# Un-normalised rows in the dispatch, biases added by TensorE, and a shorter routing pipeline

## The diff under test

The stream tile gets rows of 134 numbers, 128 of the residual stream and six for the routing (token, first expert, weight, weight difference, rstd, and minus mean times rstd), and the stores send these rows straight from the stream. The separate tile `norm_x` goes, and so does the pass that wrote it (`normalise2`, on VectorE in the first layer, on GpSimd in the second). The router's matrix has its column means subtracted in setup, so that the logits of raw rows need only be scaled by rstd (`take`). The experts normalise each row tile on ScalarE three steps ahead (`normalise`). The two passes that added a bias to the stream (`bias_values`, `bias_out`, on GpSimd) go; the biases are split into three bfloat16 rows in setup and enter the sums of TensorE as one more matmul. The logits and ranks of the first layer move from the bank of the projections to one of the transposes' banks. The order within each engine's step changes; `divide` and the routing steps come earlier, relative to the quad that they belong to.

The core of the diff:

```diff
-ROW = D + 4
+ROW = D + 6
...
@@ first_layer, gpsimd
             def root2(c):
                 u = c % 2
                 pool.wait_ge(moments2, c + 1)
-                nc.gpsimd.tensor_scalar(rstd2[u][:, :], mom2[u][:, :, 1], EPS, None, ALU.add).then_inc(part_rooted2, 1)
...
+                nc.gpsimd.tensor_tensor(rows[:, :, D + 4], root_in2[u][:, 0, :], k.const[:, C_ROOT:C_TOKEN].to_broadcast([P, BATCH]),
+                                        ALU.pow).then_inc(part_rooted2, 1)
+                pool.wait_ge(part_rooted2, 2 * c + 2)
+                nc.gpsimd.tensor_tensor(rows[:, :, D + 5], root_in2[u][:, 1, :], rows[:, :, D + 4], ALU.mult).then_inc(rooted2, 1)
-
-            def bias_values(c):
...
             for p in range(-4, 2 * QUADS + 6):
                 c = p // 2
+                if p % 2 == 0 and 0 <= c - 2 < QUADS:
+                    root2(c - 2)
                 if 0 <= p - 2 < PAIRS:
                     residual(p - 2)
-                if p % 2 == 0:
-                    for t in range((c - 3) * BATCH, (c - 3) * BATCH + 2):
+                if p % 2:
+                    for t in range((c - 2) * BATCH, (c - 2) * BATCH + 2):
                         if 0 <= t < TILES:
                             dispatch(t)
...
@@ first_layer, vector
+            def take(c):
+
+                dve.wait_ge(logits, c + 1)
+                dve.wait_ge(rooted2, c + 1)
+                scale = k.stream[:, c * BATCH:(c + 1) * BATCH, D + 4:D + 5]
+                nc.vector.tensor_tensor(logit[:, :, :], psP[1][:, 0:BATCH * EXPERTS].rearrange("p (t e) -> p t e", e=EXPERTS),
+                                        scale.to_broadcast([P, BATCH, EXPERTS]), ALU.mult).then_inc(taken, 1)
...
                 if here:
                     peak(p, 0)
                     shift(p, 0)
-                if 0 <= p - 2 < PAIRS:
-                    divide(p - 2)
-                if even and 0 <= c - 3 < QUADS:
-                    weigh(c - 3)
-                    spots(c - 3)
                 if even and 0 <= c - 2 < QUADS:
-                    normalise2(c - 2)
+                    take(c - 2)
+                if not even and 0 <= c - 2 < QUADS:
+                    spot_ranks(c - 2)
+                    weigh(c - 2)
+                    find_places(c - 2)
                 if here:
                     peak(p, 1)
                     shift(p, 1)
+                if 0 <= p - 1 < PAIRS:
+                    divide(p - 1)
+                if even and 0 <= c - 2 < QUADS:
+                    route(c - 2)
+                    count(c - 2)
...
@@ second_layer, gpsimd
-            for c in range(-3, QUADS + 7):
+            for c in range(-3, QUADS + 5):
+                if 0 <= c - 3 < QUADS:
+                    root2(c - 3)
+                if 0 <= c - 5 < QUADS:
+                    dispatch((c - 5) * BATCH + 2)
+                    dispatch((c - 5) * BATCH + 3)
                 if 0 <= c + 3 < QUADS:
                     root1(c + 3)
-                if 0 <= c + 2 < QUADS:
-                    bias_out(c + 2)
-                for t in range((c - 6) * BATCH, (c - 6) * BATCH + 2):
-                    if 0 <= t < TILES:
-                        dispatch(t)
-                if 0 <= c - 3 < QUADS:
-                    root2(c - 3)
-                    normalise2(c - 3)
-                for t in range((c - 6) * BATCH + 2, (c - 6) * BATCH + 4):
-                    if 0 <= t < TILES:
-                        dispatch(t)
+                if 0 <= c - 4 < QUADS:
+                    dispatch((c - 4) * BATCH)
+                    dispatch((c - 4) * BATCH + 1)
...
@@ second_layer, scalar
+                if 0 <= c - 4 < QUADS:
+                    rise_gap(c - 4)
                 if here:
                     rise_up(c, 0)
                 if behind:
                     out_side(c - 1, 0)
-                if 0 <= c - 5 < QUADS:
-                    rise_gap(c - 5)
...
@@ experts, scalar
+            def normalise(n, s):
+                row = rows[s % 4]
+                act.wait_ge(loaded[s % 4], (n - s % 4) * 4 + 16)
+                nc.scalar.activation(row[:, 0:D], row[:, 0:D], ACT.Identity, bias=row[:, D + 5:D + 6], scale=row[:, D + 4:D + 5])\
+                    .then_inc(normed.sem, 1)
...
                     crossed.wait(act, m)
                     nc.scalar.activation(hidT[u][:, :], psH[:, :], ACT.Copy).then_inc(crossed_copied.sem, 1)
+                if s + 3 < STEPS:
+                    normalise(n + 3, s + 3)
```

More of the change, by code:

```diff
@@ L167, in allocate @@
     k.cols = sb("cols", [P, 4])
-    k.rows = sb("rows", [P, 2, D])
+    k.offset = [sb("offset_a", [P, D], BF16), sb("offset_b", [P, D], BF16)]
     k.wgu = sb("wgu", [P, EXPERTS, 2, 2, HIDDEN], F32R)
@@ L189, in setup @@
         spread = sb("spread", [P, P])
+        rows = sb("rows", [P, 2, D])
+        wr = sb("wr", [P, EXPERTS])
+        even = sb("even", [P, P])
+        part = ctx.enter_context(nc.sbuf_tensor("setup_part", [P, 3, 2, D], BF16))
+        rest = sb("rest", [P, 2, 2, D])
         spare = sb("spare", [P, SPARE, ROW])
@@ L192, in setup @@
         first = [(raw[:, :, :], d.w_split.rearrange("w c f -> c w f")), (cols[:, :], d.cols), (k.const[:, :], d.const[:, :]),
[L193 to L196, removed]
+                 (k.wout[:, :], d.wout), (wr[:, :], d.wr)]
+        first += [(rows[:, r, :], d.rows[r:r + 1, :].to_broadcast([P, D])) for r in range(2)]
+        fixed = [(k.stream[:, :, 0:D], d.x.rearrange("(t p) c -> p t c", p=P)), (k.wv[0][:, :], d.wv)]
+        psF, psB, psE = k.bank[0], k.bank[1], k.bank[2]
         @block.sync
@@ L218, in _ @@
             last.then_inc(folded, 1)
+            pe.wait_ge(evened, 1)
+            nc.tensor.matmul(psE[:, 0:EXPERTS], even[:, :], wr[:, :], start=True, stop=True).then_inc(summed, 1)
             pe.wait_ge(bias_spread, 1)
@@ L224, in _ @@
             nc.vector.memset(k.ones[:, :], 1.0)
[L226 to L229, removed]
+            nc.vector.memset(even[:, :], 1.0 / D).then_inc(evened, 1)
+            for empty in (k.tails, spare):
+                nc.vector.memset(empty[:, :, 0:D], 0.0)
+                nc.vector.memset(empty[:, :, D + 1], -1.0)
+                last = nc.vector.memset(empty[:, :, D + 2:ROW], 0.0)
             last.then_inc(staged, 1)
+            for offset in k.offset:
+                nc.vector.memset(offset[:, :], 0.0)
             dve.wait_ge(weighed, 16 * len(first))
@@ L254, in _ @@
                                   psF[:, 2 * D:3 * D].rearrange("p (i g e) -> p g i e", g=4, e=HD))
+            dve.wait_ge(summed, 1)
+            nc.vector.tensor_tensor(k.wr[:, :], wr[:, :], psE[:, 0:EXPERTS], ALU.subtract)
             dve.wait_ge(bias_folded, 1)
-            nc.vector.tensor_tensor(k.rows[:, 1, :], k.rows[:, 1, :], psB[:, P:2 * P], ALU.add)
+            nc.vector.tensor_tensor(rows[:, 1, :], rows[:, 1, :], psB[:, P:2 * P], ALU.add).then_inc(parted, 1)
+            dve.wait_ge(parted, 1)
+            nc.vector.tensor_copy(part[:, 0, :, :], rows[:, :, :]).then_inc(parted, 1)
+            dve.wait_ge(parted, 2)
+            nc.vector.tensor_tensor(rest[:, 0, :, :], rows[:, :, :], part[:, 0, :, :], ALU.subtract).then_inc(parted, 1)
+            dve.wait_ge(parted, 3)
+            nc.vector.tensor_copy(part[:, 1, :, :], rest[:, 0, :, :]).then_inc(parted, 1)
+            dve.wait_ge(parted, 4)
+            nc.vector.tensor_tensor(rest[:, 1, :, :], rest[:, 0, :, :], part[:, 1, :, :], ALU.subtract).then_inc(parted, 1)
+            dve.wait_ge(parted, 5)
+            nc.vector.tensor_copy(part[:, 2, :, :], rest[:, 1, :, :]).then_inc(parted, 1)
+            dve.wait_ge(parted, 6)
+            for layer, offset in enumerate(k.offset):
+                for j in range(3):
+                    nc.vector.tensor_copy(offset[32 * j:32 * j + 1, :], part[32 * j:32 * j + 1, j, layer, :])
 def crossed(ap, n, tiles):
@@ L328, in first_layer @@
             ("stats", [P, BATCH, 6]), ("mom", [P, BATCH, 2]), ("root_in", [P, 2, BATCH]), ("rstd", [P, BATCH]), ("nmr", [P, BATCH])))
-        stats2, mom2, rstd2 = (two(x, s) for x, s in (
-            ("stats2", [P, BATCH, 6]), ("mom2", [P, BATCH, 2]), ("rstd2", [P, BATCH])))
+        stats2, mom2, root_in2 = (two(x, s) for x, s in (
+            ("stats2", [P, BATCH, 6]), ("mom2", [P, BATCH, 2]), ("root_in2", [P, 2, BATCH])))
         norm = sb("norm", [P, BATCH, D])
@@ L369, in keep @@
                 sp.dma_start(d.kept[c * TB:(c + 1) * TB, :].rearrange("(t p) c -> p t c", p=P),
-                             k.stream[:, c * BATCH:(c + 1) * BATCH, :]).then_inc(kept, 16)
-            for p in range(-2, 2 * QUADS + 4):
+                             k.stream[:, c * BATCH:(c + 1) * BATCH, 0:D]).then_inc(kept, 16)
+            for s in range(4):
+                weight(s)
+            for p in range(2 * QUADS + 4):
                 c = p // 2
[L374 to L380, removed]
+                if 2 * p + 4 < 2 * EXPERTS:
+                    weight(2 * p + 4)
```

(72 more changed lines are left out.)

291 lines of the change are left out of this document (129 added, 162 removed).

## The computation

```python
x = x + attn_a(_layernorm(x), Wq, bq, Wk, bk, Wv, bv)            # 16 heads of 8, blocks of 64 tokens
x = x + ffn(_layernorm(x), Wr, Wg, Wu, Wd)                       # 8 experts, top 2
x = x + attn_b(_layernorm(x), w_tor, b_tor, in_proj_w, ..., out_w, out_b)  # blocks of 16 sequences
x = x + ffn(_layernorm(x), Wr, Wg, Wu, Wd)

def ffn(x):
    logits = x @ Wr
    top_vals, top_idx = top_k(logits, 2)
    combine = sum(softmax(top_vals) * one_hot(top_idx))
    h = silu(x @ Wg[e]) * (x @ Wu[e])
    return sum over e of combine[e] * (h @ Wd[e]) / sqrt(12)
```

## Where the time went without the edit

| what | value |
|---|---|
| median of 3 runs | 1024.33 us |
| the profiled execution | 1021.76 us |
| its span, first to last instruction | 1019.9 us |
| mean granted TensorE clock | 0.846 |
| TensorE busy | 740.5 us (73%) |
| VectorE busy | 516.6 us (51%) |
| ScalarE busy | 474.6 us (47%) |
| GpSimd busy | 396.5 us (39%) |

### Profiler output for the unedited kernel

How to read it: one execution, slowest core, us unless ns; L and a number is a source line. 1 busy time by engine, 2 the same in 40 slices (tenths; PEclk the granted TensorE clock), 3 DMA queues, 4 the chain that set the end, 5 groups by cost and what they waited for, 6 DMA issues and landing times. The chain is left out here.

```text
span 1019.9 us, 26881 instructions
## 1 busy us (share of the span) xinstructions
PE 740.5 (73%) x8764; PEld 604.6 (59%) x8765; DVE 516.6 (51%) x1810; ACT 474.6 (47%) x876; POOL 396.5 (39%) x458
## 2 busy tenths in 40 slices
PE   1688887872199999999067887854205999999950
PEld 0365555552088888888035675654204888888840
DVE  3477656565155555555252665434402555555524
ACT  0698557550055555554047895521003555555520
POOL 1233656457323333333331154356770333333320
PEclk9999769765599999999658999766557999999985
DMA  7002212121111111111231100000121111111107
GB/s 200 1 13 74 67 37 60 61 64 53 55 40 47 47 47 47 47 47 40 84 118 33 25 3 12 19 27 25 42 71 29 47 49 47 47 46 48 47 22 247
DMA packets 54045, 54.51 MB, mean 53 GB/s; under 512 B 8272, under 2 KB 43472, under 8 KB 53968
## 3 DMA queue, kind: packets, MB, share of 16 engines
q1 hardware_dynamic: 42608, 32.19, 11.5%
q0 software_dynamic: 8704, 18.11, 5.5%
q10 hardware_dynamic: 2656, 3.15, 0.9%
HBM read 29.51 MB, written 23.90 MB: 52 GB/s over the span
## 5 line engine op out<-in xcount | busy, mean ns | idle before, releaser
L1581 POOL DMA_INDIRECT expert_out<-moe_b_out,moe_b_place x72 | 69.1, 960 | 152.5 <-DVE moe_b_out L1716 152.5
L1581 POOL DMA_INDIRECT expert_out<-moe_a_out,moe_a_place x72 | 68.9, 957 | 153.1 <-DVE moe_a_out L1716 153.1
L1613 PE MATMUL wide<-wgu,moe_a_hi 128*128 x288 | 96.9, 417 | 0.5 <-issue 0.5
L1613 PE MATMUL wide<-wgu,moe_b_hi 128*128 x288 | 96.9, 417 | 0.3 <-issue 0.3
L1629 PE MATMUL wide<-wd,moe_a_hidT 128*128 x576 | 76.4, 276 | 1.1 <-DVE moe_a_out L1716 0.7
L1629 PE MATMUL wide<-wd,moe_b_hidT 128*128 x576 | 76.3, 275 | 1.1 <-DVE moe_b_out L1716 0.7
L441 POOL DMA_INDIRECT routed<-la_norm_x,la_place x64 | 63.5, 992 | 34.5 <-issue 19.6
L1669 ACT ACTIVATE moe_a_glow<-wide 128x512 f32<-128x512 f32 x72 | 43.1, 598 | 69.8 <-PE wide L1613 69.7
L1669 ACT ACTIVATE moe_b_glow<-wide 128x512 f32<-128x512 f32 x72 | 43.1, 598 | 69.5 <-PE wide L1613 69.4
L1629 PEld LDWEIGHTS wide<-wd,moe_a_hidT 128*128 128x128 f32 x576 | 70.0, 192 | 1.7 <-issue 1.5
L1629 PEld LDWEIGHTS wide<-wd,moe_b_hidT 128*128 128x128 f32 x576 | 70.0, 192 | 1.5 <-issue 1.5
(11 more groups left out here) (257 smaller groups left out, 1740.2 us busy)
## 6 DMA issues: line engine op xcount, KB each, us to landing
moe_a_rows<-routed SPq DMA_DIRECT2D x72, 66.0 KB
moe_b_rows<-routed SPq DMA_DIRECT2D x72, 66.0 KB
lb_outs<-expert_out SPq DMA_DIRECT2D x8, 512.0 KB
la_stage<-in_wg SPq DMA_DIRECT2D x8, 256.0 KB, 2.7
la_stage<-in_wu SPq DMA_DIRECT2D x8, 256.0 KB, 2.9
wd<-in_wd SPq DMA_DIRECT2D x8, 256.0 KB
kept<-stream SPq DMA_DIRECT2D x8, 256.0 KB
stream<-kept SPq DMA_DIRECT2D x8, 256.0 KB
```

Of the source, the lines that this page charges most:

```text
L1581: pool.indirect_dma_start(d.expert[:, :], bass.IndirectOffsetOnAxis(ap=place[s % 4][:, 0:1], axis=0), out[u][:, :], None).then_inc(stored[ ...
L1613: last = nc.tensor.matmul(ps[u][:, :], x[u][:, :], w(j, part), start=i == 0, stop=i == 2)
```

## Timing with the edit

New time over old: 1.084, so slower.

The changed kernel took 1112.38 us, the median of 10 runs (1106.45 to 1118.54). The kernel before took 1025.35 us (1021.07 to 1036.18, 10 runs). The ratio is 1.084, with a 95% interval of 1.0797 to 1.0882: 87 us slower. All medians and ratios here leave out runs in a slower state, over 1.5% above the fastest of their kernel, which matters for one kernel alone, the one with both edits: 1019.1 us without them and 1021.8 us with them.

The account below looks back on a forecast made before the run. The prediction took GpSimd's queue to bound the layer ends, VectorE's in-order waits the attention bodies, and ScalarE's wait for TensorE to leave room in the experts. 1024.3 - 18 - 7 - 3 = 996 us, range 976 to 1014.

Parts of the forecast that it names:

- The end of the second layer: Second layer's end, GpSimd's queue the limit: eight fewer stores and no three normalising passes behind the rstd, 18 us gain.
- The end of the first layer: First layer's end, same GpSimd queue: four fewer stores and the last quad's rstd behind them, 7 us gain.
- The experts: Experts' steps: ScalarE's extra 128x128 pass, a quarter of 1.65 us, fits its wait for TensorE if rows land in time.
- The two attention bodies: Attention bodies, VectorE waiting in order: routing's new places save more than new waits cost, 3 us gain for both layers.
- some 2 us in every step: Attention bodies: `divide` waits for a transpose issued behind the next scores, some 2 us per step.
- The routing's saving: Attention bodies: the routing's new places remove part of VectorE's wait, up to 7.16 us, before copying the logits.
- The slower way that the prediction named: `divide` waits 2 us in 16 steps per body, expert rows 0.15 us late: 54 against 25, near 1050; slower 0.10.

Follow-up runs that it names:

- both edits: Changed kernel with divisions a step later again in both layers and the first layer's stores held until mixing is done: 1019.12 us, ratio 0.9929.

## Afterwards

### Why the prediction was wrong

The main cause of the 87 us is the new place of `divide` in VectorE's order. `divide` is the division of the softmax: it takes the reciprocal of the sums and scales the mixed values. It was moved into the same step as TensorE's transpose of what it reads. With only the divisions put back a step later, the changed kernel took 1033.9 us instead of 1112.4; with only the divisions moved early, the kernel before took 1084.7 us instead of 1024.9. The second cause is the time at which GpSimd sends its row stores, which now fall on TensorE's smallest matmuls (the mixing, probabilities times values, in groups of 64). With the first layer's stores held until each step's mixing was done, and the divisions left early, the changed kernel took 1083.2 us. With the divisions back and the first layer's stores held it took 1019.1 us, and with the second layer's stores held as well 1002.8 us. That is 2.4% below the 1027.3 us of the kernel before, measured beside it (four runs; the ratio lies between 0.9635 and 0.9804).

The prediction was 996 us: 1024.3 less 18, 7 and 3 us, with the experts as they were.

The end of the second layer was to give 18 us, because eight stores and three normalising passes leave GpSimd's queue behind the sixth quad's rstd. Counted from the last mixing matmul to the first row load of the experts, it gave 22.4 us. But from that rstd to the last store, the stretch that the prediction priced, it gave 9.6 us (68.7 to 59.2): 36 stores stood there for 44, as counted, and GpSimd then waited 8.7 us for the next quad. With the divisions back and the stores of both layers held, that wait was 1.1 us and the stretch 54.0 us. So the count was right, and the queue was the limit that the prediction took it for only when the body kept up; that 22.4 lies near 18 is in part luck.

The end of the first layer was to give 7 us, from four stores fewer behind the last quad's rstd. From that rstd to the last store it gave 6.2 us (22.4 to 16.3), and counted from the last mixing matmul 4.0. This step was right.

The experts were to stay the same, since ScalarE's extra pass falls into its wait for TensorE. They became 1.2 us longer each, of 222. The pass takes 0.48 us and ScalarE still waits 0.62 us behind it. This was right.

The two attention bodies, each layer up to its last mixing matmul, were to gain 3 us together, and this is the step that failed: they lost 56.0 and 58.0 us. The prediction saw that `divide` would wait "for a transpose issued behind the next scores, some 2 us in every step", and set this against what the routing's new places would save, without adding up either. By its own figure the wait comes to 64 us in the 32 steps of the two bodies, and it set no sum against that, but one wait of 7.16 us in front of the logits, of which a part was to go. Both sides of that balance were off as well.

The wait was not 2 us. In the first layer it was 4.9 us on average (58.9 us in 12 waits), in the second 8.0 us (63.7 us in 8 waits). Two microseconds are what the scores alone take at the lower clock (1.98 us; 1.09 at the higher). But VectorE reaches `divide` while TensorE is still in that step's mixing, so the wait holds the rest of the mixing, the transposes and the scores: in one step of the first layer VectorE stood from 170.12 to 179.14 us, while TensorE mixed until 174.24, transposed, made the next scores, and ended the transpose for `divide` at 179.10. That step's mixing was also torn by stores, for about 3.6 us.

Nor was the wait one that an engine with slack absorbs. VectorE was busy 51% of the span before, so a few microseconds a step could look cheap. But behind `divide` stand the maximum and the shift of the next scores, which TensorE's next transposes need. A late division makes TensorE late, and then the next division is late again: the two engines walk in lockstep where before they worked a step apart. TensorE shows the other half of it, in its waits for `la_prob`, VectorE's shifted scores, before it can make new ones (total us, times, longest). Kernel before, first layer, 60 to 215 us:

```profile
PE wide L548 <- DVE la_prob L685: 6.8, 4, 2.5
```

Kernel after, first layer, 60 to 270 us:

```profile
PE wide L570 <- DVE la_prob L701: 16.2, 9, 3.0
```

With only the divisions moved early, on the kernel before, it was 20.2 us in 16 waits (60 to 250 us), so this comes with the divisions and not with the stores. The Trainium skill, "Trainium Architecture — The Big Picture", section "Inside one NeuronCore", says that each engine has its own instruction stream and that engines meet only through semaphores. The trace agrees: VectorE did nothing in the 9.02 us before one `divide`, while scores that did not depend on it were ready for the last microsecond.

The routing's saving came only in part, and not at the logits. VectorE's wait for ScalarE's exponential in the routing weights (`la_total` and `lb_total`), 17.0 us in the first layer and 31.4 in the second before, is in neither list of its waits after (60 to 270 us and 580 to 800 us). But its wait in front of the logits was 23.5 us in five waits before and 44.8 us in six after. With the divisions put back it was 54.8 us, in a layer 40 us shorter, and with the first layer's stores held as well 49.3 us, in a layer of 252.0 us where the kernel before took 255.4. So that longer wait is not where the change lost its time.

What the prediction did not have at all was the stores. It counted how many of them stand at the ends, and took for granted that the others, earlier in the body, cost nothing there. They were brought a step or more nearer to their quad, and in this order they run while TensorE mixes. The 16 mixing groups of the first layer took 23.4 us before and 55.3 us after. The price stood in the trace of the kernel before, where one of these groups met stores and took 3.81 us in place of 1.09, torn in the same way:

```profile
216.21 1.55 PE L584 MATMUL wide<-la_probT,la_stand 128*18 128x64 f32 x51
...
216.73 0.96 POOL L441 DMA_INDIRECT routed<-la_norm_x,la_place  x1 [0.30 <-issue]
...
218.21 0.29 PE L584 MATMUL wide<-la_probT,la_stand 128*18 128x64 f32 x4 [0.45 <-issue]
218.95 0.32 PE L584 MATMUL wide<-la_probT,la_stand 128*18 128x64 f32 x5 [0.45 <-issue]
```

With the divisions late again, holding the first layer's stores gave 14.8 us, and holding the second layer's some 18 us more. With the divisions early, holding the first layer's alone gave 29.2 us, in all likelihood because a longer mixing also lengthens the wait of `divide`.

TensorE's granted clock fell as well. These are the first layer's bodies of the kernel before and of the kernel after in the view by stretch (start to end; us; busy us and instructions of PE, PEld, DVE, ACT and POOL; granted clock; DMA share; GB/s). Before:

```profile
18.80:230.60 211.80, 163.55 (x2280) 110.38 (x2280) 132.62 (x390) 140.67 (x236) 102.84 (x127) 0.85 0.18 53
```

After:

```profile
19.90:287.70 267.80, 195.55 (x2301) 127.98 (x2301) 126.39 (x364) 142.79 (x237) 103.07 (x140) 0.77 0.15 43
```

The clock in the body went from 0.85 to 0.77 of 2.4 GHz, that is, more of the stretch at the lower level of 1.2 GHz, in a body where TensorE paused more. It came back with the divisions: over the whole span it was 0.846 before, 0.805 after, 0.840 with the divisions put back, 0.815 in the kernel before with them moved early, and 0.810 with only the first layer's stores held. So the lower clock goes with the early divisions. How much of the 87 us it makes was not measured by itself.

The slower way that the prediction named had the right place, the new wait of `divide` in all steps of both bodies, at 2 us each, and it needed late expert rows besides. Its 54 us are a slip: 2 us in 16 steps are 32, and late rows 21.6, so they hold one body. With both bodies the same terms give 86 us and end near 1085 us, not 1050. The rows were not late: of the 72 normalising passes of each experts stage only the first two waited for their rows. The early divisions alone were enough, at 1084.7 us on the kernel before; that the corrected sum comes out at the same time is luck, since it holds 21.6 us for rows that were on time.

The rest of the change was worth nearly what had been hoped of it, 28 us. The kernel with the divisions put back and both layers' stores held took 24.5 us less than the kernel before (1002.83 against 1027.34). Its second layer's end was 54.2 us against 76.5, its second body 199.5 against 200.3, its first body 219.0 against 211.8. What those 7 us in the first body are was not taken apart; the bias matmuls, the logits' new bank and the earlier weight loads are all in it.

### What to carry to other kernels

In a software pipeline on in-order engines, a consumer that is moved into the same step as its producer has to be priced by all that the producer's engine does first, and by what stands behind the consumer in its own engine's order; one step of distance was worth some 60 to 80 us of about 1,000 here. A small wait in every step belongs in the sum, times the steps: the 2 us that the prediction saw make 64, and they stood in no term of its own. When work is taken from an engine's end and moved into the body, look at what it will run beside: the same stores cost 15 to 29 us in the first layer by falling on small matmuls, and a single such meeting in the trace before showed the price. A long wait is not yet a cost: VectorE's wait for the logits grew by 10 us while its layer became 40 us shorter, and halving another, for the output projection in the second layer (34.7 to 16.1 us), left the kernel's time where it was.

### What the runs showed of the hardware

Indirect stores of GpSimd slowed the issue of many small matmuls. A mixing group of the first layer, 64 matmuls of 128x64 outputs with a weight load of 18 columns each, took 1.09 us at a granted clock of 1.0 and 1.91 us at 0.5 with no store beside it. In the kernel after, eight groups with 2.6 to 3.4 us of stores beside them took 4.6 to 5.6 us. The clock is not the reason: one took 5.54 us at 1.00, another 5.52 us at 0.50. The matmuls then come in clumps of four or five, which start 0.72 to 0.75 us apart at either clock (170.86 and 171.61 us in the kernel after at 0.50, 218.21 and 218.95 in the kernel before at 1.00, and 613.08 and 613.80 among the second layer's scores with the divisions back and the first layer's stores held, at 1.00), with pauses for which the profile names nothing but issue. In all, stores ran beside the 16 groups for 28.6 us, and the groups took 27.2 us longer than with the stores held. Other work of GpSimd, up to 1.5 us beside a group, left it at its length.

That the two coincide, and that holding the stores back ends it, is shown three times. The first layer's groups went from 55.3 to 28.1 us with the divisions early and from 38.2 to 25.6 us with the divisions late; the second layer's mixing groups went from 38.4 to 28.6 us, and its score groups, also 64 small matmuls, from 34.6 to 26.3. What they contend for is open. Stores are not all that stretches a group either: in the second layer of the kernel before, three mixing groups took 2.2 to 2.7 us for 1.31 at the full clock with no store beside them.

The pauses are not tied to the loading of instruction pages: four of the nine slow groups of the first layer after have no instruction packet while they run, and a fast group of 1.09 us at 85 us has one of 16 KB beside it. The Trainium skill, "Runtime: NRT & Kernel Launch", section "Instruction fetch mechanics", says that an engine's instructions come in 16 KiB blocks, at a cost that is mostly hidden; the packet of 16 KB beside a fast group agrees with that.
